# The first expert layer's results are gathered and added to x in the key stage

### Which function is being tuned?

```
x = x + L0_xattn(layernorm(x), ctx, ...)
x = x + L0_ffn(layernorm(x), ...)        # 8 experts, one per token
x = x + L1_xattn(ctx, layernorm(x), ...) # keys and queries of this layer
x = x + L1_ffn(layernorm(x), ...)        # 8 experts, two per token

# end of L0_ffn
hdn  = relu(einsum('ecd,edf->ecf', buf, w1) + b1)
eout = einsum('ecf,efd->ecd', hdn, w2) + b2
out  = eout[idx, safe_pos] * (top_prob * keep)[:, None]

# start of L1_xattn; x is the context here, latents is layernorm(x)
xn = layernorm(x, ln_x_g, ln_x_b)
ln = layernorm(latents, ln_l_g, ln_l_b)
q  = ln @ Wq.T
kv = concatenate([xn @ Wkv.T, ln @ Wlkv.T], axis=1)
qn = rmsnorm(q, qn_g) * SCALE;  kn = rmsnorm(k, kn_g)
```

### What was edited?

The gathers leave `stage_experts` and stand at the start of GpSimd's stream in `stage_keys`; their destination, `G.Y`, and the semaphores are the same. VectorE adds the tile of sequence 0 inside the first `stats`, and the other seven after `centre_again(0)`, ahead of the loop. ScalarE waits for the last of these additions before it writes the values, as `G.VN` lies over `G.Y`. The load of `Wkv` moves ahead of the seven small loads. The stores of `out` that `stage_experts` could do were not in use. The removed lines of `stage_experts`, and all that changed in `stage_keys`:

```diff
 # stage_experts, VectorE, after the loop over experts
-            for n in range(top):
-                for b in range(B):
-                    dve.wait_ge(s_g[b], 16 * (n + 1))
-                    if n:
-                        dve.wait_ge(*VG(f"x{n - 1}_{b}"))
-                    dve.scalar_tensor_tensor(G.X[:, b, :], got[:, b, :], G.wt[:, n, b:b + 1], G.X[:, b, :],
-                                             ALU.mult, ALU.add).then_inc(*VG.done(f"x{n}_{b}"))
 # stage_experts, GpSimd, after the loop over experts
-            for n in range(top):
-                for b in range(B):
-                    if n:
-
-                        pool.wait_ge(*VG(f"x{n - 1}_{b}"))
-                    pool.indirect_dma_start(got[:, b, :], None, ye[:, :],
-                                            bass.IndirectOffsetOnAxis(ap=G.slot[:, n, b:b + 1], axis=0)).then_inc(s_g[b], 16)
...
 # stage_keys
+        s_g, got = G.gathered, G.Y
+        VG = Steps(c.sem("combined"), [f"x{b}" for b in range(B)])
...
             load_rows(0)
+            sp.dma_start(Wkv, I["WkvT"].rearrange("(k p) n -> p k n", p=128)).then_inc(s_wkv, 16)
             sp.dma_start(rows[:, 0, :], row_bcast(I["ln_l_g"], T)).then_inc(s_k, 16)
             sp.dma_start(rows[:, 1, :], row_bcast(I["ln_l_b"], T)).then_inc(s_k, 16)
             for i, n in enumerate(("qn_g", "kn_g")):
                 for h in range(2):
                     sp.dma_start(gam[64 * h:64 * h + 64, i:i + 1], I[n]).then_inc(s_k, 16)
             sp.dma_start(gx[:], I["ln_x"]).then_inc(s_k, 16)
-            sp.dma_start(Wkv, I["WkvT"].rearrange("(k p) n -> p k n", p=128)).then_inc(s_wkv, 16)
             sp.dma_start(Wq[:], I["WqT"].rearrange("(k p) n -> p k n", p=128)).then_inc(s_wq, 16)
             sp.dma_start(Wl[:], I["WlkvT"].rearrange("(k p) n -> p k n", p=128)).then_inc(s_wl, 16)
...
             pool.memset(mv[:], 1.0).then_inc(*G0.done("mv0"))
+            for b in range(B):
+                pool.indirect_dma_start(got[:, b, :], None, G.ye0[:, :],
+                                        bass.IndirectOffsetOnAxis(ap=G.slot[:, 0, b:b + 1], axis=0)).then_inc(s_g[b], 16)
...
-            def stats(b):
+            def combine(b):
+                dve.wait_ge(s_g[b], 16)
+                dve.scalar_tensor_tensor(G.X[:, b, :], got[:, b, :], G.wt[:, 0, b:b + 1], G.X[:, b, :],
+                                         ALU.mult, ALU.add).then_inc(*VG.done(f"x{b}"))
+
+            def stats(b, first=False):
                 dve.wait_ge(s_cr, 16 * b + 16)
                 for j in range(NJ):
                     dve.bn_stats(st[:, j, :], CR[:, j, :]).then_inc(*VP.done(f"st{j}"))
+                if first:
+                    combine(0)
+                    dve.wait_ge(*VG("x0"))
                 dve.bn_stats(st[0:T, NJ, :], G.X[:, one(b), :].rearrange("p o d -> p (o d)")).then_inc(*VP.done("stx"))
...
-            stats(0)
+            stats(0, first=True)
             centre(0)
             dve.wait_ge(s_k, 112)
...
             centre_again(0)
+            for b in range(1, B):
+                combine(b)
+            dve.wait_ge(*VG(f"x{B - 1}"))
             with dve.Fori(0, B - 1) as b:
                 batch(b)
...
                 roots(b, 1)
+                act.wait_ge(*VG(f"x{B - 1}"))
                 for i in range(3):
                     act.wait_ge(*PR(f"v{i}", b))
```

More of the change, by code:

```diff
@@ L1332, in stage_experts @@
         Y = c.sb("Y", [R, NT, D])
-        got = G.Y
         pt = c.ps("pt", [128, 2, 512])
@@ L1337, in stage_experts @@
         s_b1, s_b2, s_x, s_y = (c.sem(n) for n in ("b1_in", "b2_in", "rows_in", "rows_out"))
-        s_g = G.gathered
         s_free = c.sem("results_free")
-        if out is not None:
-            s_out = c.sem("x_out")
         PT = Steps(c.sem("turned"), [f"t{k}" for k in range(KD)])
@@ L1347, in stage_experts @@
         V = Steps(c.sem("vector"), [f"y{n}" for n in range(NT)], ahead=1)
-        VG = Steps(c.sem("combined"), [f"x{n}_{b}" for n in range(top) for b in range(B)])
         block = c.block()
@@ L1404, in _ @@
             next_ones(E - 2, slots[0], rows=False, weights=NS == 1)
-            if out is not None:
-                for b in range(B):
-                    sp.wait_ge(*VG(f"x{top - 1}_{b}"))
-                    sp.dma_start(out[b], G.X[:, b, :]).then_inc(s_out, 16)
-                sp.wait_ge(s_out, 16 * B)
         @block.vector
```

### Where does the old version spend its time?

One profiled execution on the slowest core, in us unless ns is written; L12 is line 12 of the kernel. 1 busy time (PEld: TensorE's weight loads), 2 busy tenths in 40 slices (PEclk: granted clock), 3 DMA queues, 4 the chain that ended last, 5 costly groups with the idle time before them and its releaser, 6 DMA issues. The chain is left out here.

```text
span 2021.4 us, 23706 instructions
## 1 busy us (share of the span) xinstructions
PE 1667.0 (82%) x8164; PEld 1262.0 (62%) x8165; DVE 736.6 (36%) x1589; ACT 512.1 (25%) x1137; POOL 241.2 (12%) x278
## 2 busy tenths in 40 slices
PE   4487878789989994699994999899729978988892
PEld 2476756663359994577762444455427778988882
DVE  6995599956560223000004444234320000000003
ACT  2134444420012221122211333345302212122210
POOL 0002343430020000100001000122030000000003
PEclk9555988769989996799996999689858989989996
DMA  6500223121020022799924000100254415455503
GB/s 176 192 1 22 85 88 97 45 106 52 0 83 1 1 84 90 279 333 308 322 69 161 16 16 8 29 0 0 75 178 184 183 57 198 167 202 201 201 19 114
DMA packets 91442, 224.65 MB, mean 111 GB/s; under 512 B 11176, under 2 KB 24888, under 8 KB 82593
## 3 DMA queue, kind: packets, MB, share of 16 engines
q1 hardware_dynamic: 84129, 204.33, 29.1%
q0 software_dynamic: 7168, 18.45, 2.9%
HBM read 198.99 MB, written 23.76 MB: 110 GB/s over the span
## 5 line engine op out<-in xcount | busy, mean ns | idle before, releaser
L1757 PE MATMUL pair_ph<-g_XT,slot_W 128*128 128x240 f32 (+6 forms) x1024 | 197.2, 358 | 42.3 <-issue 42.3
L1757 PEld LDWEIGHTS pair_ph<-g_XT,slot_W 128*128 128x128 f32 x1024 | 184.2, 203 | 54.8 <-issue 44.4
L1766 PE MATMUL pair_py<-g_NY,slot_W 128*128 128x240 f32 (+6 forms) x1024 | 182.1, 340 | 4.3 <-ACT g_NY L1712 3.2
L1766 PEld LDWEIGHTS pair_py<-g_NY,slot_W 128*128 128x128 f32 x1024 | 171.5, 190 | 14.9 <-ACT g_NY L1712 5.2
L1676 DVE TENSOR_SCALAR g_NY<-pair_py,pair_b2e 128x240 f32<-128x240 f32 (+6 forms) x32 | 13.9, 434 | 405.4 <-PE pair_py L1766 405.4
L1512 PE MATMUL ffn_py<-slot_W,g_XT 128*125 128x512 f32 x256 | 111.9, 595 | 0.7 <-issue 0.5
L1424 DVE TENSOR_TENSOR ffn_Y<-ffn_py,ffn_b2r 125x512 f32<-125x512 f32 x8 | 5.5, 691 | 247.5 <-PE ffn_py L1512 247.5
L1712 ACT ACTIVATE g_NY<-pair_ph,pair_b1e 128x240 f32<-128x240 f32 (+6 forms) x128 | 55.5, 434 | 142.9 <-PE pair_ph L1757 142.8
L1098 PE MATMUL mlp_ph<-g_XT,slot0a_W 128*128 128x200 f32 x512 | 90.2, 337 | 0.7 <-ACT g_XT L1032 0.7
L1458 ACT ACTIVATE g_XT<-ffn_ph,ffn_b1e 128x125 f32<-128x125 f32 x128 | 46.7, 365 | 166.2 <-PE ffn_ph L1493 166.2
L1098 PEld LDWEIGHTS mlp_ph<-g_XT,slot0a_W 128*128 128x128 f32 x512 | 87.9, 193 | 1.0 <-issue 1.0
(11 more groups left out here) (357 smaller groups left out, 2765.5 us busy)
## 6 DMA issues: line engine op xcount, KB each, us to landing
slot_W<-in_e_w_dram SPq DMA_DIRECT2D x28, 4096.0 KB, 23.5
slot0a_W<-in_e_w_dram SPq DMA_DIRECT2D x4, 4096.0 KB, 23.2
slot0a_W<-in_ctxT_dram SPq DMA_DIRECT2D x8, 1083.0 KB, 9.8
slot0a_rows<-in_ctx_dram SPq DMA_DIRECT2D x8, 960.0 KB
rows<-slot0a_W SPq DMA_DIRECT2D x1, 6400.0 KB
pair_XE<-rows SPq DMA_DIRECT2D x8, 768.0 KB, 4.5
results<-pair_Y POOLq DMA_DIRECT2D x8, 768.0 KB, 4.1
front_Wf<-in_Wf_dram SPq DMA_DIRECT2D x8, 512.0 KB, 3.5
```

Source lines behind the costliest of these rows:

```text
L1757: ins = pe.matmul(ph[:, f % 4, 0:w], W1[:, k, f * 128:(f + 1) * 128], XET[:, k, 0:w], start=k == 0, stop=k == KD - 1)
L1766: ins = pe.matmul(py[:, m % 2, 0:w], W2[:, f, m * 128:(m + 1) * 128], HT[:, f, 0:w], start=f == 0, stop=f == KF - 1)
```

### How long did it take before?

| | |
|---|---|
| time, median of 3 runs | 2020.06 us (2018.92 to 2027.18) |
| profiled execution, its own time | 2023.2 us |
| profiled execution, its span | 2021.4 us |
| granted TensorE clock, mean | 0.865 of full speed |
| PE busy | 1667.0 us, 82% of the span |
| DVE busy | 736.6 us, 36% |
| ACT busy | 512.1 us, 25% |
| POOL busy | 241.2 us, 12% |

### What was predicted before the run?

The prediction took TensorE to set the pace from the key stage's first product. An earlier start removes 15.0 us, less 2 to 3 given back: 12.5 us off 2020.06 gives 2007.5 us, range 2003.5 to 2012.0.

### Did it help?

The kernel needs nearly the same time, 0.37% less.

| | before | after |
|---|---|---|
| time, median | 2022.23 us (19 runs, 2016.31 to 2027.44) | 2014.28 us (19 runs, 2006.41 to 2024.92) |
| ratio after / before | | 0.9963, 95% interval 0.9950 to 0.9976 |
| profiled execution: time, span | 2023.2, 2021.4 us | 2014.67, 2013.0 us |
| mean granted clock | 0.865 | 0.868 |

The ratio is a gain of 7.5 us with an interval of 4.9 to 10.1 us: 0.37% faster, where 12.5 us had been forecast.

A forecast was written before the change was run, and what follows sets the result against it.

The forecast's parts named there:

- The key stage starts about 15.0 us earlier: Key stage's start: it would begin about 1063.5 us, near the first gather, instead of 1078.57, removing about 15.0 us.
- Waiting for the first gather and adding it costs about 2 us: VectorE's statistics of x, sequence 0: 5.3 us plus 1 us contention with Wkv, against 4.4 before; about 2 us lost.
- 1.6 MB of gathers make Wl some 4 us later: Wl's load: 14.0 us to land plus some 4; needed about 10 us after TensorE's first product, not quite late.
- What brings TensorE's first product forward comes off the end: From the key stage's first product TensorE sets the pace, busy 116.59 of 117.00 us in the loop, so earlier products save time.
- The seven additions cost nothing: VectorE ahead of the loop: some 5.5 us of additions fall into its wait for the next context rows, at no cost.
- The way to a time of 2022 us: Gathers share DMA engines with 5 MB of weights; late landings stall TensorE's first round: 15 us given back, 2 for clock.
- The wait in ScalarE's loop is met: ScalarE's loop: the wait added by the change would already be satisfied, with no cost put on it.

### Why was the prediction wrong in size?

It forecast 2007.5 us, a gain of 12.5 us, with a range from 2003.5 to 2012.0. The kernel took 2014.28 us, and the gain is 7.5 us (4.9 to 10.1). The direction was right, the amount not. Some 2.2 us of the miss in the time are its starting point, a median of 3 runs that 19 runs put at 2022.23. As a gain its range was 8.1 to 16.6 us, and 7.5 lies just under that too.

**The main cause.** The key stage does start 14.9 us earlier, but 9.5 us of that go back before its first product. The eight gathers, 1.6 MB in 2 KB rows, were moved from a stretch in which the DMA engines were 38% busy into one in which they are 98% busy, with 5.9 MB of loads to move, and every gather and load but the stage's first takes longer to land. The change also put seven small loads behind a weight matrix of 1.5 MB. TensorE's first product comes 20.98 us after the stage's start instead of 11.45. Taking the change apart splits these 9.5 us:

- 2.8 us are the order of the loads, as a balance: with the small loads ahead of Wkv again, the first gather was added 2.5 us sooner and the wait of 3.58 us for the small loads was gone, but TensorE waited 3.03 us for Wkv. The first product came 18.16 us after the start.
- 3.6 us are the other seven gathers. With these left out as well, TensorE did not wait for Wkv and the first product came after 14.53 us, and holding them back until Wkv had landed gave 14.28 us.
- 3.1 us are left. They are the wait for the first gather and its addition: with that one gather VectorE's statistics of x began 7.44 us after the start, 3.05 us later than before.

Measured to the first score product of the next stage, the gain is 5.8 us in one profile of each kernel, within the interval of the timed gain. The rest of the difference between two single profiles lies in unchanged code, which took 9.6 us more or less ahead of the change and up to 12.4 us more or less behind it from one profile to the next; what moves it was not tried.

**Point by point.**

- The key stage starts about 15.0 us earlier: right, 18.78 us after the last results are issued before, 3.88 us after.
- Waiting for the first gather and adding it costs about 2 us, 1 us of it contention with Wkv: the term that failed by size. VectorE's statistics of x began 4.4 us after the stage's start before, 10.2 us after the change, a loss of 5.8 us. The first gather was added 8.5 us after its issue, where 4.0 to its landing and 1 of contention had been put. With Wkv issued behind the small loads the statistics began at 7.75 us.
- Missing in the sum: the small loads. The diff puts Wkv ahead of them, and the sum had no term for it. VectorE then waits 3.58 us for `gx`. With this move alone, and no gather in the stage, the wait was 4.12 us and the time 0.27% above before (interval 0.09% to 0.45%).
- 1.6 MB of gathers make Wl some 4 us later: mis-sized too. Four us for 1.6 MB is 400 GB/s. Wl took 21.3 us to land instead of 14.0, 7.3 more, and was still in time. The queue table of the kernel before already had the price: 848 packets of the queue that the gathers use, 1.90 MB with the write of the last results, took 7.1 us of all 16 engines, about 270 GB/s. Beside the loads they took 7.6, and the loads 18.8 instead of 16.4. The time from the stage's start to the landing of the last thing in that queue, the second context rows, rose from 20.4 to 27.9 us, by 7.5 us.
- What brings TensorE's first product forward comes off the end: right for this change, where the first product came 5.4 us sooner and the next stage 5.8. With the loads landing as they did it would have held for 1.6 us more, not for the 12.5 us of the forecast. VectorE's next round needs the second context rows, which stand behind all weights, and TensorE needs that round. In the kernel before TensorE already lost 0.2 us to it; in the changed kernel those 1.6 us were to spare. With the seven gathers held until Wkv was there, and the small loads first, the first product came 6.7 us sooner than with the change, yet TensorE then stood still for 6.78 us in the first round and the next stage began 2.4 us later, since the additions now held up VectorE's round.
- The seven additions cost nothing: right for this change. They ended at 1078.9 us, and VectorE waited 3.06 us more for the context rows. With the gathers held they did cost, as told above.
- The way to a time of 2022 us that the prediction named (gathers and weights share the DMA engines, each lands late, TensorE stalls in its first round) had the mechanism but not the place. A gather took 9.3 us instead of 4.0, yet the loss, 9.5 us, fell ahead of the first product. In the first round TensorE waited neither for Wl nor for the additions.
- The wait in ScalarE's loop is met: right. In the profile no instruction of ScalarE waits for an addition.

"DMA: Bandwidth & Descriptors" in the Trainium skill, section "Queues, rings and completion order", states that each DMA engine takes turns between the queue rows that have work, a packet at a time. The 9.3 us of a gather beside the weights, against 4.0 alone, agree with such sharing; no run here shows the turns themselves.

### What carries over to other kernels?

A transfer moved off the critical path is not free where it lands: read the share of the DMA engines in both stretches first (38% and 98% here), and price the transfer in engine time from its own queue's row, not in bytes at the best rate (7.1 us here with the last write, not 4); beside other traffic even that was too little by 2.9 us for gathers and loads together. Then list what the next stage waits for in the order of landing: after the first of these has been brought forward the next one binds, here after 1.6 us more. Small loads that gate the first arithmetic stood better ahead of the first large one on the queue: putting them behind it, alone, cost 0.27%. Issuing them from another engine's queue did not bring them past it.

### What did the runs show of the hardware?

- A 3 KB load behind a 1.5 MB one on the same queue arrived 8.3 us after its issue (issue at 1078.94, used at 1087.2), with no traffic but that queue's own. Issued from ScalarE's queue instead, beside the weights and gathers, it took 16.9 us.
- Eight gathers of 100 rows of 2 KB beside 5.9 MB of loads took 9.3 to 13.2 us each from issue to landing (median of eight, by kernel), and 4.0 us ahead of the loads. Apart from each other, the 16 engines moved about 260 GB/s in the gathers' own time and 360 in the loads'. Side by side the same 7.8 MB took 26.4 us of all 16 engines instead of 23.5.
- With TensorE idle for 6.78 us inside the loop the granted clock fell from 1.00 to 0.62 in the stretch behind it, and the next 8 products took 5.74 us against 3.67 for the last 8 like them before.
